# Idle products in the waits of the opening, a new order of the first loads, and a new instruction order in a transformer block

**Profile.** One profiled execution on the slowest core, in us unless ns is written; L12 is line 12 of the kernel. 1 busy time (PEld: TensorE's weight loads), 2 busy tenths in 40 slices (PEclk: granted clock), 3 DMA queues, 4 the chain that ended last, 5 costly groups with the idle time before them and its releaser, 6 DMA issues.

```text
span 133.9 us, 2388 instructions; the slowest of 8 cores (129.5 to 133.9 us)
## 1 busy us (share of the span) xinstructions
PE 126.4 (94%) x807; PEld 63.1 (47%) x807; DVE 85.8 (64%) x177; ACT 63.7 (48%) x125; POOL 43.0 (32%) x63
## 2 busy tenths in 40 slices
PE   6998999999999999899999999999999999999980
PEld 1665465534333445345446336444546554443640
DVE  0366175724894874788602958688987978865760
ACT  3132611258714667796302768645596435615110
POOL 6055261891299524304510354183004000000000
PEclk9999999999999999999999999999999999999999
DMA  4891310120002301240000000006359803940015
GB/s 114 170 279 23 71 39 0 21 47 0 0 0 54 77 2 39 58 99 6 0 0 0 5 0 0 0 6 174 87 130 233 171 0 88 235 130 0 5 31 156
DMA packets 10876, 8.53 MB, mean 64 GB/s; under 512 B 7868, under 2 KB 9161, under 8 KB 10860
## 3 DMA queue, kind: packets, MB, share of 16 engines
q1 hardware_dynamic: 10568, 8.15, 25.0%
q10 hardware_dynamic: 296, 0.23, 0.9%
HBM read 6.54 MB, written 1.73 MB: 62 GB/s over the span
## 4 chain that ended last, share of the span: by engine, by line
PE 89%; DVE 3%; DMA 2%; ACT 2%; issue 1%
PE work L913 15%; PE work L935 14%; PE work L890 7%; PE work L1032 7%; PE work L1018 6%; PE work L855 6%; PE work L1053 5%; PE work L877 3%; PE work L953 3%; PE work L940 2%; DMA patches<-in_patches 2%; PE work L921 2%; PE work L866 2%; PE work L1066 2%; PE work L809 2%; PE work L1005 2%
## 5 line engine op out<-in xcount | busy, mean ns | idle before, releaser
L1649 DVE TENSOR_REDUCE minus_max<-work 128x1 f32<-128x816 f32 (+1 forms) x28 | 27.7, 1005 | 16.8 <-PE work L890 16.6
L913 PE MATMUL work<-shifted,x 64*128 64x408 f32 x96 | 24.0, 574 | 0.8 <-DVE xc L1663 0.4
L1374 ACT ACTIVATE probs<-work 128x816 f32<-128x816 f32 x24 | 20.3, 848 | 7.2 <-PE work L913 6.9
L669 POOL TENSOR_TENSOR rstd<-var,minus_half 102x8 f32<-102x8 f32 (+1 forms) x9 | 13.9, 1542 | 27.4 <-DVE var L1626 24.4
L935 PE MATMUL work<-probs,keys 128*64 128x408 f32 x96 | 20.3, 518 | 0.0
L890 PE MATMUL work<-x_hi,query_hi 64*128 64x408 f32 x56 | 15.1, 522 | 0.7 <-DVE minus_max L1649 0.3
L1778 DVE SCALAR_TENSOR_TENSOR scaled<-work,minus_b,spread 128x816 f32<-128x816 f32 x12 | 12.7, 1064 | 3.5 <-PE work L1032 2.7
L913 PEld LDWEIGHTS work<-shifted,x 64*128 64x128 f32 x96 | 8.3, 195 | 8.2 <-issue 5.8
L890 PEld LDWEIGHTS work<-x_hi,query_hi 64*128 64x128 f32 x56 | 6.5, 210 | 11.8 <-issue 11.5
L1455 ACT ACTIVATE act<-work 128x816 f32<-128x816 f32 x12 | 10.0, 854 | 4.0 <-PE work L1018 3.9
L1032 PE MATMUL work<-act,late 64*64 64x408 f32 x48 | 10.7, 510 | 0.0
(11 more groups left out here) (136 smaller groups left out, 184.7 us busy)
## 6 DMA issues: line engine op xcount, KB each, us to landing
spread<-share_rows SPq DMA_DIRECT2D x18, 204.0 KB, 4.4
key_rows<-lifted_rows SPq DMA_DIRECT2D x8, 102.0 KB
keys<-key_rows SPq DMA_DIRECT2D x8, 96.0 KB
out<-h SPq DMA_DIRECT2D x3, 192.0 KB
late<-in_late SPq DMA_DIRECT2D x1, 409.5 KB, 7.4
patches<-in_patches SPq DMA_DIRECT2D x1, 392.0 KB, 6.2
last_keys<-key_rows SPq DMA_DIRECT2D x16, 6.0 KB
patches<-in_patches SPq DMA_DIRECT2D x2, 98.0 KB, 3.1
```

Source lines behind the costliest of these rows:

```text
L669: pool.tensor_tensor(into, values, tokens_of(minus_half[:, :], b, k, p), ALU.pow).then_inc(rstd_ready[k][b], 1)
L913: mm = pe.matmul(bank(u, r)[:, 0:HALF], x1[rows, b % RING, k * P:(k + 1) * P], side(shifted[rows, b % 2, :], h), start=True, stop=True)
L1374: act.activation(probs[:, b % 2, 2 * k:2 * k + 2, h * HALF:(h + 1) * HALF], pair(u), ACT.Exp, scale=SCALE).then_inc(read[u.bank], 1)
L1649: dve.tensor_reduce(minus_max[0:n, b, t:t + 1], pair(u)[0:n], AX.XY, ALU.max, negate=True).then_inc(read[u.bank], 1)
```

**Starting point.**

| what | value |
|---|---|
| time, median of 3 runs | 135.97 us (135.74 to 136.36) |
| the profiled execution's own time | 135.9 us |
| its span on the slowest core (core 2) | 133.9 us |
| spans of the 8 cores | 129.5 to 133.9 us |
| TensorE busy, core 2 | 126.4 us (94%) |
| VectorE busy | 85.8 us (64%) |
| ScalarE busy | 63.7 us (48%) |
| GpSimd busy | 43.0 us (32%) |
| TensorE's share of the chain that ended last | 89% |

**Computes.**

```python
h = _L0_tok_ref(x, W, b)                       # patches @ W.T + b
h = jnp.concatenate([h, txt], axis=1)          # 784 + 32 tokens
h = h + _L0_attn_ref(_layernorm(h), ...)       # softmax(Q K^T / 8) V, one head, biases on Q, K, V
h = h + _L0_ffn_ref(_layernorm(h), ...)        # router 64 -> 32 -> 6, softmax, top 2, softmax of the two;
                                               # 6 experts, each 64 -> 64 -> 64 -> 64 with two relus
```

**Modification.**

- `wake` stands at 28 places of TensorE's opening in place of 6: four ahead of the first embedding, nine before the first prepared product, and the others between the layernorm, query, score and shift products of image 0.
- ScalarE's queue loads the token bias (98 rows of it) and then the text before the identity matrix; bias and identity had been one load.
- SyncE's queue waits for the text to be there before it issues the query weights and all that follows.
- The diagonal of image 0 is made in four pieces (tiles 0-2, 3, 4-5, 6) in place of three (0-3, 4-5, 6).
- Five call lists (SyncE, GpSimd, TensorE, ScalarE, VectorE) and the bank list are in a new order, most of all where images overlap.

```diff
-MAX_TILES = [(range(0, 4), range(4, 6), range(6, NT))] + [(range(0, 5), range(5, NT))] * (IMAGES - 1)
+MAX_TILES = [(range(0, 3), range(3, 4), range(4, 6), range(6, NT))] + [(range(0, 5), range(5, NT))] * (IMAGES - 1)
...
+            sp.wait_ge(text_loaded, 16)
             sp.dma_start(query_pack[:, :], query_in).then_inc(query_loaded, 16)
...
             act.dma_start(embed_w[:, :], embed_in).then_inc(embed_loaded, 16)
-            act.dma_start(early[:, :], early_in).then_inc(early_loaded, 16)
+            bias_columns = columns(EARLY, "token_bias")
+            act.dma_start(token_bias[0:SEEN], early_in[0:SEEN, bias_columns]).then_inc(bias_loaded, 16)
             act.dma_start(h1[SEEN:ROWS, :, :], text_in).then_inc(text_loaded, 16)
+            act.dma_start(ident, early_in[:, columns(EARLY, "ident")]).then_inc(ident_loaded, 16)
```

More of the change, by code:

```diff
@@ L89 @@
 BANK_USES = (
+    (0, ("wake", 0), 7, 1),
+    (0, ("wake", 1), 7, 1),
+    (0, ("wake", 2), 7, 1),
+    (0, ("wake", 3), 7, 1),
     (0, ("embed", 0), 0, 1),
     (0, ("embed", 1), 1, 1),
-    (0, ("wake", 0), 7, 1),
+    (0, ("wake", 4), 7, 1),
+    (0, ("wake", 5), 7, 1),
+    (0, ("wake", 6), 7, 1),
+    (0, ("wake", 7), 7, 1),
+    (0, ("wake", 8), 7, 1),
+    (0, ("wake", 9), 7, 1),
+    (0, ("wake", 10), 7, 1),
+    (0, ("wake", 11), 7, 1),
+    (0, ("wake", 12), 7, 1),
     (0, ("turned",), 0, 1),
-    (0, ("wake", 1), 7, 1),
@@ L95 @@
-    (0, ("score_w",), 0, 1),
-    (0, ("wake", 2), 7, 1),
+    (0, ("wake", 13), 7, 1),
     (1, ("embed", 0), 1, 1),
[L98 to L103, removed]
-    (0, ("scores", 0), 0, 2),
[L105 to L116, removed]
+    (0, ("first_w",), 0, 1),
+    (0, ("score_w",), 2, 1),
+    (0, ("norm1", 0), 3, 1),
+    (0, ("wake", 14), 7, 1),
+    (0, ("wake", 15), 7, 1),
+    (0, ("wake", 16), 7, 1),
+    (0, ("wake", 17), 7, 1),
+    (0, ("norm1", 1), 1, 1),
+    (2, ("embed", 0), 3, 1),
+    (3, ("embed", 0), 4, 1),
+    (0, ("query",), 5, 2),
@@ new lines @@
+    (0, ("wake", 18), 7, 1),
+    (0, ("wake", 19), 7, 1),
+    (0, ("wake", 20), 7, 1),
+    (0, ("scores", 0), 0, 2),
+    (0, ("scores", 1), 2, 2),
+    (0, ("wake", 21), 7, 1),
+    (0, ("wake", 22), 7, 1),
+    (0, ("wake", 23), 7, 1),
+    (0, ("scores", 2), 0, 2),
+    (0, ("wake", 24), 7, 1),
+    (0, ("wake", 25), 7, 1),
+    (0, ("scores", 3), 2, 2),
+    (1, ("norm1", 0), 4, 1),
+    (0, ("scores", 4), 0, 2),
+    (0, ("wake", 26), 7, 1),
+    (0, ("wake", 27), 7, 1),
+    (0, ("scores", 5), 2, 2),
@@ L117 @@
+    (0, ("shift", 0), 5, 1),
+    (0, ("scores", 6), 0, 2),
+    (0, ("scores_t", 0), 4, 2),
     (1, ("query",), 2, 2),
     (0, ("scores_t", 1), 0, 2),
-    (0, ("shift", 1), 5, 1),
-    (0, ("scores_t", 2), 6, 2),
+    (0, ("shift", 1), 6, 1),
+    (0, ("scores_t", 2), 4, 2),
     (1, ("scores", 0), 0, 2),
-    (0, ("scores_t", 3), 4, 2),
-    (0, ("scores_t", 4), 6, 2),
+    (0, ("scores_t", 3), 6, 2),
+    (0, ("scores_t", 4), 4, 2),
     (1, ("scores", 1), 0, 2),
-    (0, ("scores_t", 5), 4, 2),
@@ L126 @@
-    (1, ("scores", 2), 6, 2),
+    (0, ("scores_t", 5), 6, 2),
+    (1, ("scores", 2), 4, 2),
     (0, ("blend",), 0, 1),
-    (1, ("scores", 3), 4, 2),
-    (1, ("scores", 4), 6, 2),
-    (1, ("scores", 5), 4, 2),
+    (1, ("scores", 3), 6, 2),
+    (1, ("scores", 4), 4, 2),
     (2, ("norm1", 0), 1, 1),
+    (1, ("scores", 5), 6, 2),
+    (2, ("query",), 4, 2),
     (1, ("scores", 6), 6, 2),
-    (2, ("query",), 4, 2),
     (0, ("scores_t", 6), 1, 1),
+    (2, ("scores", 0), 6, 2),
     (1, ("shift", 0), 2, 1),
-    (2, ("scores", 0), 6, 2),
@@ L137 @@
     (2, ("scores", 1), 1, 2),
+    (2, ("scores", 2), 6, 2),
     (1, ("shift", 1), 3, 1),
-    (2, ("scores", 2), 6, 2),
-    (2, ("scores", 3), 2, 2),
-    (3, ("norm1", 0), 1, 1),
+    (2, ("scores", 3), 0, 2),
+    (3, ("norm1", 0), 2, 1),
     (1, ("scores_t", 0), 6, 2),
-    (2, ("scores", 4), 0, 2),
-    (1, ("scores_t", 1), 2, 2),
+    (2, ("scores", 4), 2, 2),
+    (1, ("scores_t", 1), 0, 2),
     (2, ("scores", 5), 6, 2),
-    (1, ("scores_t", 2), 0, 2),
-    (2, ("scores", 6), 2, 2),
@@ L148 @@
-    (1, ("scores_t", 3), 6, 2),
-    (3, ("query",), 0, 2),
-    (0, ("attn",), 2, 2),
+    (1, ("scores_t", 2), 2, 2),
+    (2, ("scores", 6), 0, 2),
+    (3, ("query",), 6, 2),
+    (1, ("scores_t", 3), 2, 2),
+    (0, ("attn",), 0, 2),
     (2, ("shift", 0), 4, 1),
-    (3, ("scores", 0), 6, 2),
+    (3, ("scores", 0), 2, 2),
     (2, ("shift", 1), 5, 1),
-    (2, ("scores_t", 0), 2, 2),
+    (2, ("scores_t", 0), 0, 2),
     (3, ("scores", 1), 4, 2),
-    (1, ("scores_t", 4), 6, 2),
     (2, ("scores_t", 1), 2, 2),
+    (1, ("scores_t", 4), 0, 2),
@@ L158 @@
     (3, ("scores", 2), 4, 2),
-    (1, ("scores_t", 5), 6, 2),
     (2, ("scores_t", 2), 2, 2),
+    (1, ("scores_t", 5), 0, 2),
     (3, ("scores", 3), 4, 2),
-    (2, ("scores_t", 3), 6, 2),
-    (3, ("scores", 4), 2, 2),
+    (2, ("scores_t", 3), 2, 2),
+    (3, ("scores", 4), 0, 2),
     (2, ("scores_t", 4), 4, 2),
[L165 to L180, removed]
-    (2, ("attn",), 0, 2),
[L182 to L187, removed]
@@ L188 @@
-    (1, ("logits",), 1, 1),
-    (3, ("scores_t", 5), 4, 2),
[L190 to L195, removed]
+    (3, ("scores", 5), 2, 2),
+    (1, ("blend",), 0, 1),
+    (2, ("blend",), 1, 1),
+    (1, ("scores_t", 6), 5, 1),
+    (0, ("norm2",), 4, 1),
+    (3, ("scores", 6), 2, 2),
+    (0, ("router",), 5, 1),
+    (3, ("shift", 0), 6, 1),
+    (2, ("scores_t", 5), 2, 2),
@@ new lines @@
+    (1, ("attn",), 4, 2),
+    (0, ("logits",), 0, 1),
+    (0, ("bias",), 2, 1),
+    (2, ("scores_t", 6), 3, 1),
+    (3, ("scores_t", 0), 4, 2),
+    (3, ("scores_t", 1), 2, 2),
+    (3, ("shift", 1), 7, 1),
+    (3, ("scores_t", 2), 4, 2),
+    (2, ("attn",), 0, 2),
+    (3, ("scores_t", 3), 6, 2),
+    (3, ("scores_t", 4), 2, 2),
+    (1, ("norm2",), 0, 1),
+    (3, ("blend",), 1, 1),
+    (1, ("router",), 0, 1),
+    (1, ("logits",), 0, 1),
+    (3, ("scores_t", 5), 4, 2),
+    (0, ("weights",), 0, 1),
@@ L196 @@
+    (3, ("scores_t", 6), 7, 1),
+    (2, ("norm2",), 2, 1),
+    (2, ("router",), 0, 1),
+    (2, ("logits",), 0, 1),
+    (0, ("expert_w",), 7, 1),
     (3, ("attn",), 4, 2),
     (1, ("weights",), 6, 1),
-    (0, ("hidden1", 0), 0, 2),
-    (1, ("hidden1", 0), 2, 2),
+    (0, ("hidden1", 0), 2, 2),
+    (1, ("hidden1", 0), 0, 2),
     (0, ("hidden1", 1), 6, 2),
     (0, ("hidden2", 0), 4, 2),
+    (0, ("hidden1", 2), 2, 2),
     (1, ("hidden1", 1), 0, 2),
@@ L204 @@
     (0, ("hidden2", 1), 2, 2),
[L205 to L219, removed]
-    (2, ("hidden1", 2), 6, 2),
[L221 to L226, removed]
+    (1, ("hidden1", 2), 4, 2),
+    (2, ("hidden1", 1), 6, 2),
+    (0, ("hidden2", 2), 0, 2),
+    (0, ("moe",), 4, 2),
+    (1, ("hidden2", 0), 2, 2),
+    (3, ("norm2",), 6, 1),
+    (1, ("hidden2", 1), 6, 2),
+    (3, ("router",), 0, 1),
+    (2, ("weights",), 1, 1),
+    (0, ("back",), 2, 2),
+    (3, ("logits",), 0, 1),
+    (3, ("hidden1", 0), 6, 2),
+    (1, ("moe",), 4, 2),
+    (1, ("hidden2", 2), 0, 2),
+    (3, ("hidden1", 1), 6, 2),
+    (3, ("hidden1", 2), 2, 2),
+    (2, ("hidden1", 2), 6, 2),
+    (2, ("hidden2", 0), 0, 2),
+    (1, ("back",), 2, 2),
+    (3, ("weights",), 4, 1),
+    (3, ("hidden2", 0), 6, 2),
+    (2, ("hidden2", 1), 0, 2),
+    (3, ("spread", 0), 4, 2),
+    (3, ("spread", 1), 2, 2),
+    (3, ("spread", 2), 0, 2),
     (2, ("moe",), 4, 2),
-    (3, ("spread", 0), 2, 2),
-    (3, ("spread", 1), 0, 2),
-    (3, ("spread", 2), 6, 2),
     (2, ("hidden2", 2), 2, 2),
[L232 to L237, removed]
+    (3, ("hidden2", 1), 0, 2),
+    (3, ("hidden2", 2), 6, 2),
+    (3, ("moe",), 2, 2),
+    (3, ("back",), 0, 2),
+    (2, ("back",), 6, 2),
 )
@@ L386, in encoder_kernel @@
         embed_loaded = sem("embed_loaded")
-        early_loaded = sem("early_loaded")
+        bias_loaded = sem("bias_loaded")
+        ident_loaded = sem("ident_loaded")
         query_loaded = sem("query_loaded")
@@ L622, in _ @@
             store_keys(2)
+            load_keys(2)
             load_keys(1)
@@ L742, in _ @@
             pool.wait_ge(ones_made, 7)
-            pool.wait_ge(early_loaded, 16)
+            pool.wait_ge(ident_loaded, 16)
+            pool.wait_ge(bias_loaded, 16)
             pool.tensor_tensor(fold[:, :], ident[:, 0:D], ident[:, D:P], ALU.add).then_inc(fold_made, 1)
@@ L750, in _ @@
             subtract1(1, 0)
+            add_bias(2, 0)
             root1(1, 0)
             norm1(1, 0)
+            subtract1(2, 0)
             diagonal(0, 0)
-            lift(1)
[L755 to L761, removed]
+            diagonal(0, 1)
+            add_bias(3, 0)
+            round1(1)
+            diagonal(0, 2)
+            diagonal(0, 3)
+            root1(2, 0)
+            lift(1)
             norm1(2, 0)
+            diagonal(1, 0)
             subtract1(3, 0)
+            round1(2)
+            diagonal(1, 1)
+            root1(3, 0)
             lift(2)
```

(254 more changed lines are left out.)

19 lines of the change are left out of this document (9 added, 10 removed).

**Estimate beforehand.** The slowest core was taken to bound the time, with TensorE full after the opening. The sum 135.97 - 4.2 - 1 + 1 gave about 131.8 us, put at 131.0 us, range 128.6 to 133.8 us.

**After the run.** The kernel now needs 3.3% less time.

The kernel after takes 131.79 us (median of 4 runs, 131.15 to 133.61) against 136.17 us before (median of 4). The ratio of the two is 0.9667, with an interval of 0.9604 to 0.9729: 3.3% faster. The ratio leaves out the slow run of 133.61 us and goes by the mean of the other three, 131.6 us.

The account below looks back on a forecast made before the run.

Parts of the forecast that it names:

- The cores differ only in the opening: Opening, all cores: full clock before the scores brings the slowest core to about core 5's 129.7 us, gaining 4.2 us.
- A half clock although the clock column shows 0.998: Core 2's opening: it runs at half clock, 0.70 us against 0.46 us a pair, and loses 4.9 us.
- TensorE is full from the end of the opening on: After the opening: TensorE has no idle time, so what is lost in the opening comes back nowhere.
- Up to 1 us more: Opening: earlier full clock, bias and text ahead of the identity, and finer diagonal pieces may give 1 us more.
- The new order of the later stages counts 0: Later stages: the new order can do little, as TensorE has no idle time there; counted as 0.
- The idle products themselves cost 1 us: Opening: three or four of the 22 new idle products, 0.38 us each, may outlast their waits, about 1 us.
- The sum, 131.8 us, put down to 131.0 us: Whole kernel: terms give about 131.8 us; likeliest case put at 131.0 us, as idle products fill mostly real waits.
- The prediction's way to a slower end: Opening: cores still fall to half clock, idle products delay image 0's real ones some 2 us; 138 us, slower chance 0.07.

**Why the prediction was right, and which of its terms were not.**

The main cause of the measured outcome is TensorE's clock in the opening. In the kernel before, with six idle products, TensorE stood at half clock for 7 to 20 us of the opening on six of eight cores by the clock column, and on core 2, whose column misses it, up to about 31 us by its products. With 28 the clock stayed full on all eight from about 7 us on. Put alone into the kernel before, the 28 idle products took it from 136.38 to 132.56 us (ratio 0.9718, 0.9664 to 0.9772); the kernel after with only six of them took 137.16 us (ratio to before 1.0065). So the cause is shown from both sides.

- *The cores differ only in the opening, and the slowest falls to about the fastest's 129.7 us, a gain of 4.2 us.* Right, and slightly too large: with the idle products alone the gain was 3.8 us, their own cost included. (The fastest core took 129.5 us; 129.7 us is core 5.) The time is that of the slowest of eight cores, so the gain is near the distance from the worst core to the best, and not the mean: in one execution of each kernel the start of the first blend product (image 0's probabilities with its keys, the mark at which the opening ends) moved by 4.2 us on the latest core (35.3 to 31.1 us) and by 2.2 us in the mean (32.7 to 30.5 us).
- *A half clock although the clock column shows 0.998.* This was read on core 2 from the time of one pair of score products (0.70 us against 0.46 us on core 5), and it held: on core 2 the same tile takes 0.45 us after. The Trainium skill, "TensorE: Matmul & The Clock Gate", section "Seeing it yourself", warns that the clock's trace events have been seen to be unreliable on trn2; the trace of before agrees, with 0.998 beside 0.70 us.
- *TensorE is full from the end of the opening on, so nothing comes back.* Right: from the first blend product to the end it took 98.8 us before and 98.4 us after.
- *Up to 1 us more from earlier full clock, from bias and text first, and from finer diagonal pieces.* This step failed as it was put. From earlier full clock nothing is to be seen: in the kernel before with 28 idle products core 2 stands at 20.82 and 30.05 us, where core 5 of before stood at 20.62 and 30.04 us; what it may give is hidden by the idle products' own cost. The loads likely cost: with the loads of before put back into after the time was 130.91 us, ratio 0.9604 against 0.9667, or 0.9 us. Holding the later loads back until the text is there delays the patches of images 2 and 3 (issued at 6.86 us instead of 3.00 us), whose embedding the new order puts ahead of image 0's query product; TensorE stood idle for 1.56 us there, and the query product started at 15.58 us instead of 13.99 us.
- *The new order of the later stages counts 0.* For the later stages this is about right: from the first blend product to the end the cores took 99.2 us in the mean with the old order and 98.6 us with the new one, and these 0.6 us are no larger than the late delays of single cores. But the sum had no term for the new order of the opening. Two kernels that share the 28 idle products and the loads of before, and differ in order and diagonal pieces, have ratios of 0.9718 (0.9664 to 0.9772) with the old order and 0.9604 (0.9567 to 0.9641) with the new one: 1.2%, or 1.6 us, of which 0.9 us lie ahead of the first blend product (mean start 30.5 to 29.6 us). How much of this is the diagonal's four pieces, which belong to the term above, was not tried. With the loads of after the gain was hardly there: 0.9667 against 0.9718, intervals that overlap. And with only six idle products the same order and loads were 0.65% slower than before.
- *The idle products themselves cost 1 us.* About right in size, though three or four at 0.38 us are 1.1 to 1.5 us. Put alone into before they moved image 0's query product from 12.5 to 13.0 us in the mean of the cores, and from there to the sixth score tile all eight took 7.88 to 7.90 us, where the two cores of before that ran this stretch at full clock took 7.35 and 7.36 us. In the kernel after, the four ahead of the first embedding cost almost nothing: with those four taken out it took 131.82 us, as image 0's query product waits behind a later embedding and absorbs most of what they delay.
- *The sum, 131.8 us, put down to 131.0 us because the idle products fill real waits.* Measured 131.79 us, which is the sum; the step down to 131.0 us failed, as the idle products did cost about what the sum had for them. That the sum fits so well is partly luck: order and diagonal pieces gave 1.6 us and the loads took about 0.9 us back, where the sum had up to 1 us for loads, diagonal pieces and earlier clock together.

The prediction's way to a slower end, cores that still fall to half clock with the idle products holding up real ones, did not happen in the opening in any of the traces with 24 or 28 idle products.

**What to carry to other kernels.**

Where the cores of one program differ by more than the noise, compare the fastest and the slowest at a common mark before looking for anything to optimise: the mark tells in which stage they part, and the duration of one product there tells whether it is the clock. An opening in which TensorE mostly waits, and in which its clock falls, is worth filling with products that nobody reads: here they cost about 1 us and gave 3.8 us net. Every order has to be judged with that clock held: the new order and loads together were 0.5% faster than the old ones with 28 idle products (within the noise) and 0.65% slower with six. Before holding a load back, look which instruction of an in-order queue now stands behind it.

**What the runs showed of the hardware.**

TensorE's clock stood at half although TensorE was busy by the profile nearly all the time: core 0 before reads 4.48, 4.91 and 4.14 us busy of 5 us in three stretches in a row, all at 0.50. Core 0 after is at 1.00 with 3.95 and 4.25 us busy from 15 to 25 us. The busy column alone does not tell the two apart; a half clock also makes each product longer (0.70 against 0.45 us a pair) and so fills the column. Nor did it take a long wait: on core 0 before no wait of TensorE in the opening was longer than 0.99 us. The Trainium skill, "TensorE: Matmul & The Clock Gate", section "What's actually happening", has it that "the default state is throttled, and activity releases the throttle"; that more idle products kept it released in all cores agrees.

The clock can also fall late. Core 4 of the profiled execution of after, by stretches (us; busy us of TensorE, its weight loads, VectorE, ScalarE and GpSimd; granted clock, DMA share, GB/s):

```profile
104.00:106.00 2.00, 0.85 (x8) 0.61 (x12) 1.86 (x7) 0.00 (x0) 0.00 (x0) 1.00 0.05 10
106.00:108.00 2.00, 2.00 (x16) 0.80 (x12) 1.29 (x5) 0.85 (x2) 0.00 (x0) 0.51 0.34 100
108.00:110.00 2.00, 2.00 (x20) 0.82 (x16) 0.63 (x3) 0.23 (x3) 0.00 (x0) 0.63 0.84 240
```

Its timeline shows what came before the fall and what the expert products took then:

```profile
105.15 0.65 PE L1103 MATMUL work<-early,patches 128*102 128x128 f32 x4 [1.17 <-DVE patches L1842]
...
108.22 0.88 PE L1058 MATMUL work<-act,late 64*64 64x408 f32 x1
```

TensorE had stood idle for 1.17 us waiting for VectorE, the clock went to half for about 3.5 us, and the products that took 0.50 us on core 1 at that stage took 0.88 us. By its expert products core 4 was 1.1 us behind core 1 after the wait (105.73 against 104.62 us) and 2.8 us behind when the clock was full again (109.53 against 106.73 us), so the wait took 1.1 us and the half clock 1.7 us. This core ended 2.7 us behind the next slowest. It is one core in one execution, and that the wait brought the fall is argued, not shown. A late delay need not be the clock: in before with 28 idle products core 1 ended 1.5 us behind the next slowest with its clock at 1.00 up to 125 us.
